# An attention and expert-layer kernel on Trainium2: head outputs transposed by DMA instead of TensorE, with a third early output group

## The diff under test

SyncE issues two transposing DMA transfers for each step, from `bl` straight into `attn_T`, each with 128 partitions by 256 elements of bf16 (64 KB). TensorE's transposes and ScalarE's copies go. VectorE waits for these transfers before it writes a `bl` buffer again. PSUM bank 5 now holds a third early token group: GAPS_END gives 22 filler matmuls to a step where it gave 15, and the order of the banks changes. The parts left out rename bank numbers and waits to match.

```diff
@@ -38,14 +38,14 @@
 
 GAPS = [5, 5, 3, 5, 4, 2, 3, 3]
 LAST_FILL = -(-(len(UNITS) - 2 * NQF) * 32 // sum(GAPS))
-GAPS_END = [3, 3, 2, 2, 1, 1, 2, 1]
+GAPS_END = [4, 4, 2, 3, 2, 2, 3, 2]
 
 D_EARLY = 30
 
 NFULL = 6
 ZC = 3328
 
-BK = [6, 7, 0, 1, 2, 3, 4, 5]
+BK = [6, 7, 5, 0, 1, 2, 3, 4]
 
 
 def _rope_cache(S=4096, Dh=DH, base=10000.0):
...
@@ -299,11 +298,20 @@
         for k in range(3, NTX):
             x_tile(k)
 
+        for i in range(NSTEP):
+            hp, c = i // 4, i % 4
+            e.wait_ge(s_bl, 4 * (i + 1))
+            for h in range(2):
+                e.dma_start_transpose(
+                    out=attn_T[:, 2 * hp + h, 256 * c:256 * c + 256].rearrange("p (a b) -> p a b", a=2),
+                    in_=bl[i & 1][:, h, :, :].rearrange("p a b -> p (a b)")).then_inc(s_tr[i & 1], 16)
+
         def residual(t):
             e.dma_start(out=xre[t & 1][:, :], in_=xb_dram[t * 128:(t + 1) * 128, :]).then_inc(s_xre[t & 1], 16)
 
         e.wait_ge(s_xb, 16 * NT)
-        e.wait_ge(s_at, NSTEP)
+        for p in range(2):
+            e.wait_ge(s_tr[p], 16 * NSTEP)
         residual(0)
         residual(1)
         for t in range(NT):
...
@@ -489,16 +498,6 @@
                                  skip_group_check=True)
             m.then_inc(s_av)
 
-        def at_transposes(i):
-            e.wait_ge(s_bl, 4 * (i + 1))
-            if i >= 1:
-                e.wait_ge(s_ate, i)
-            for h in range(2):
-                for qh in range(2):
-                    n = 2 * h + qh
-                    m = e.transpose(psb[5][:, n * 128:(n + 1) * 128], bl[i & 1][:, h, qh, :], identB[:, :])
-            m.then_inc(s_at)
-
         def o_mm(s, t, d):
 
             p = 4 * s + d // 8
@@ -515,18 +514,19 @@
 
         def o_early(t, d0=0, d1=D_EARLY):
 
-            if t < 2 and d0 == 0:
+            if t < 3 and d0 == 0:
                 e.wait_ge(s_qf, len(UNITS))
             for d in range(d0, d1):
                 if d == 0 or d == 28:
-                    e.wait_ge(s_ate, 56 if d == 0 else 60)
+                    for p in range(2):
+                        e.wait_ge(s_tr[p], 16 * (56 if d == 0 else 60))
                 o_mm(0, t, d)
                 yield
 
-        def o_first_two():
+        def o_first_three():
             for d0, d1 in ((0, 16), (16, D_EARLY)):
-                yield from o_early(0, d0, d1)
-                yield from o_early(1, d0, d1)
+                for t in range(3):
+                    yield from o_early(t, d0, d1)
 
         for j in range(6):
             if j == 0:
@@ -539,7 +539,7 @@
             gaps = GAPS if i < LAST_FILL else GAPS_END
             if i == LAST_FILL:
                 fill(rest, 64)
-                rest = o_first_two()
+                rest = o_first_three()
             if more:
                 scores(i + 1, 0)
             fill(rest, gaps[0])
@@ -554,8 +554,6 @@
             if more:
                 scores(i + 1, 3)
             fill(rest, gaps[4])
-            if i >= 1:
-                at_transposes(i - 1)
             fill(rest, gaps[5])
             if more:
                 scores(i + 1, 4)
@@ -564,13 +562,12 @@
             fill(rest, gaps[7])
             if more:
                 scores(i + 1, 5)
-        fill(rest, 2 * D_EARLY)
-
-
-        fill(o_early(2), D_EARLY)
-        at_transposes(NSTEP - 1)
+        fill(rest, 3 * D_EARLY + 1)
+
+
         fill(o_early(3), D_EARLY)
-        e.wait_ge(s_ate, NSTEP)
+        for p in range(2):
+            e.wait_ge(s_tr[p], 16 * NSTEP)
         for t in range(4):
             for d in range(D_EARLY, 32):
                 o_mm(0, t, d)
...
@@ -794,7 +791,7 @@
                 step(e.scalar_tensor_tensor(at2[qh][:, :], ps[3 + qh][:, 129:257], u12[w][:, qh:qh + 1],
                                             at1[qh][:, :], ALU.mult, ALU.add))
             if h == 0 and i >= 2:
-                e.wait_ge(s_at, i - 1)
+                e.wait_ge(s_tr[i & 1], 32 * (i // 2))
             for qh in range(2):
                 e.wait_ge(s_ch, ch - 1 + qh)
                 e.scalar_tensor_tensor(bl[i & 1][:, h, qh, :], ps[3 + qh][:, 258:386], u4[w][:, qh, 1:2],
@@ -959,26 +956,12 @@
             e.activation(out=sig[i & 1][:, j, :], in_=ps[n % 3], func=AF.Sigmoid, scale=SCALE,
                          bias=kbias_s[:, c * 6 + j:c * 6 + j + 1]).then_inc(s_sig)
 
-        def at_evict(i):
-            hp, c = i // 4, i % 4
-            e.wait_ge(s_at, i + 1)
-            e.activation(out=attn_T[:, 2 * hp:2 * hp + 2, 256 * c:256 * c + 256],
-                         in_=psb[5][:, 0:512].rearrange("p (h q) -> p h q", h=2),
-                         func=AF.Copy).then_inc(s_ate)
-
         e.wait_ge(s_cst, 32)
         for j in range(6):
             sigmoid(0, j)
-        for i in range(NSTEP):
-            if i + 1 < NSTEP:
-                for j in range(4):
-                    sigmoid(i + 1, j)
-            if i >= 1:
-                at_evict(i - 1)
-            if i + 1 < NSTEP:
-                for j in range(4, 6):
-                    sigmoid(i + 1, j)
-        at_evict(NSTEP - 1)
+        for i in range(NSTEP - 1):
+            for j in range(6):
+                sigmoid(i + 1, j)
 
         e.activation(out=lnv[0][:, :], in_=eps_s[:, :], func=AF.Ln)
 
...
```

More of the change, by code:

```diff
@@ L225, in build_program @@
     s_bl = sem("s_bl")
-    s_at = sem("s_at")
-    s_ate = sem("s_ate")
+    s_tr = [sem("s_tr0"), sem("s_tr1")]
     s_pmm = sem("s_pmm")
@@ L601, in router @@
                 e.wait_ge(s_ra, 16)
-            e.wait_ge(s_pev, 56 + 3 + r) if r < 2 else e.wait_ge(s_mg, r - 1)
+            e.wait_ge(s_pev, 56 + 4 + r) if r < 2 else e.wait_ge(s_mg, r - 1)
             for d in range(32):
@@ L609, in mid_transpose @@
             e.wait_ge(s_mg, r + 1)
-            e.wait_ge(s_pev, 56 + 5) if r == 0 else e.wait_ge(s_mte, r)
+            e.wait_ge(s_pev, 56 + 6) if r == 0 else e.wait_ge(s_mte, r)
             e.transpose(psb[2][:, 0:128], midg[r & 1][:, :], identB[:, :]).then_inc(s_mt)
         def b_bank(s, t):
-            return ps[3 + t % 3] if s == 0 else ps[BK[t]]
+            return ps[(5, 3, 4)[t % 3]] if s == 0 else ps[BK[t]]
         def b_mm(s, t, d):
@@ L622, in b_mm @@
                 if s == 0:
-                    e.wait_ge(s_pev, 56 + 6 + t) if t < 3 else e.wait_ge(s_yev, t - 2)
+                    e.wait_ge(s_pev, 56 + (3, 7, 8)[t]) if t < 3 else e.wait_ge(s_yev, t - 2)
                 elif s == 1:
@@ L1024, in z_evict @@
         def z_evict(s, t):
-            bank = ps[3 + t % 3] if s == 0 else ps[BK[t]]
+            bank = ps[(5, 3, 4)[t % 3]] if s == 0 else ps[BK[t]]
             e.wait_ge(s_ymm, 8 * s + t + 1)
```

## The computation

```python
# two batches x 4096 tokens x 4096 features, 32 heads of 128, one K and V head
Q = (ln(x) @ Wq.T); K = ln(x) @ Wk.T; V = ln(x) @ Wv.T     # Q, K rotated (RoPE)
for i in range(0, S, 256):                                  # windows of 512 keys
    attn = sigmoid(Qw @ Kw.T * SCALE); attn = attn / attn.sum(-1)
    wout = attn @ Vw                # the overlap of two windows is blended:
    out = (1 - alpha) * out + alpha * wout
x = x + ln(out.reshape(B, S, 4096) @ Wo.T)
h = ln(x)                           # base layer, plus rank-16 experts, top 2 of 8
x = x + ln(h @ base_W.T + 2.0 * experts(h, softmax_top2(h @ router_W.T)))
```

## The kernel as it stood

| what | before |
|---|---|
| median time | 1730.68 us |
| profiled execution's own time | 1729.31 us |
| its span, slowest core | 1727.6 us |
| TensorE matmuls busy | 1642.7 us (95%) |
| VectorE busy | 734.2 us (42%) |
| ScalarE busy | 565.8 us (33%) |
| TensorE on the chain that ended last | 88% |

### Profiler output for the unedited kernel

How to read it: one execution, slowest core, us unless ns; L and a number is a source line. 1 busy time by engine, 2 the same in 40 slices (tenths; PEclk the granted TensorE clock), 3 DMA queues, 4 the chain that set the end, 5 groups by cost and what they waited for, 6 DMA issues and landing times.

```text
span 1727.6 us, 27476 instructions; the slowest of 8 cores (1720.6 to 1727.6 us)
## 1 busy us (share of the span) xinstructions
PE 1642.7 (95%) x10320; PEld 880.1 (51%) x10320; DVE 734.2 (42%) x1879; ACT 565.8 (33%) x828; POOL 61.5 (4%) x120
## 2 busy tenths in 40 slices
PE   3699999999999999989999999999899999999996
PEld 2576455555555555544444444444564444444764
DVE  3687577677677767762011100117620100111155
ACT  3555444444444444451011100116640100110155
POOL 0000000000000000000000000000000000000000
PEclk9899999999999999999999999999999999999998
DMA  9957343544444422226844444446926444443468
GB/s 247 248 189 164 45 75 64 83 75 67 75 81 67 81 50 50 50 50 130 146 74 73 76 80 80 82 73 202 204 84 119 83 74 76 77 76 74 77 223 312
DMA packets 28448, 183.80 MB, mean 106 GB/s; under 512 B 3616, under 2 KB 4640, under 8 KB 9248
## 3 DMA queue, kind: packets, MB, share of 16 engines
q0 software_dynamic: 15936, 113.35, 38.7%
q1 hardware_dynamic: 12384, 68.71, 11.8%
HBM read 270.23 MB, written 33.55 MB: 176 GB/s over the span
## 4 chain that ended last, share of the span: by engine, by line
PE 88%; DMA 5%; DVE 4%; issue 1%; ACT 1%; DVEq 0%; SPq 0%; ACTq 0%; POOLq 0%
PE ps_all L407 25%; PE ps_all L509 23%; PE ps_all L628 19%; PE ps_all L487 5%; PE ps_all L471 5%; DMA xst<-x_ext 3%; PE ps_all L690 3%; DMA wp<-base_p 2%; PE ps_all L673 2%; PE ps_all L699 2%; PE ps_all L441 1%; PE ps_all L442 1%; PE ps_all L428 1%; DVE y L853 1%; PE ps_all L499 1%
## 5 line engine op out<-in xcount | busy, mean ns | idle before, releaser
L407 PE MATMUL ps_all<-ln1T,wq 128*128 128x512 bf16 x2048 | 522.4, 379 | 1.4 <-DVE rt L739 1.4
L509 PE MATMUL ps_all<-wp,attn_T 128*128 128x512 bf16 x2048 | 450.1, 380 | 1.0 <-DVE rt L739 1.0
L959 ACT ACTIVATE sig<-ps_all,kbias_s 128x512 bf16<-128x512 f32 x384 | 256.0, 686 | 277.5 <-PE ps_all L471 274.5
L628 PE MATMUL ps_all<-wp,ln2T 128*128 128x512 bf16 x1536 | 342.5, 380 | 4.2 <-DMA wp<-base_p 3.4
L509 PEld LDWEIGHTS ps_all<-wp,attn_T 128*128 128x128 bf16 x2048 | 199.5, 98 | 237.4 <-issue 2.0
L407 PEld LDWEIGHTS ps_all<-ln1T,wq 128*128 128x128 bf16 x2048 | 193.0, 98 | 201.4 <-issue 4.4
L628 PEld LDWEIGHTS ps_all<-wp,ln2T 128*128 128x128 bf16 x1536 | 149.6, 98 | 182.5 <-issue 5.9
L880 DVE BATCH_NORM_STATS2 bnz<-zt 128x6 f32<-128x512 bf16 (+1 forms) x56 | 36.3, 655 | 298.5 <-ACT zt L1028 298.5
L988 ACT ACTIVATE y<-ps_all 128x512 bf16<-128x512 f32 x64 | 37.9, 597 | 343.4 <-PE ps_all L509 343.4
L813 DVE BATCH_NORM_STATS2 bny_a<-y 128x6 f32<-128x512 bf16 x32 | 21.9, 692 | 291.8 <-ACT y L988 291.7
L471 PE MATMUL ps_all<-q,kT 128*128 128x512 bf16 x384 | 135.5, 380 | 4.1 <-ACT sig L959 2.4
(11 more groups left out here) (104 smaller groups left out, 1198.2 us busy)
## 6 DMA issues: line engine op xcount, KB each, us to landing
wq<-wq_p POOLq DMA_DIRECT2D x32, 1024.0 KB, 10.6
wp<-wo_p POOLq DMA_DIRECT2D x32, 1024.0 KB, 9.5
wp<-base_p POOLq DMA_DIRECT2D x32, 1024.0 KB, 8.4
xst<-x_ext SPq DMA_DIRECT2D x24, 1024.0 KB, 12.6
out<-ost SPq DMA_DIRECT2D x32, 512.0 KB, 3.0
xb_scratch<-x_ext POOLq DMA_DIRECT2D x8, 1024.0 KB, 18.7
xre<-xb_scratch SPq DMA_DIRECT2D x8, 1024.0 KB, 6.8
x_scratch<-y SPq DMA_DIRECT2D x8, 1024.0 KB, 10.3
```

The source lines that it names most:

```text
L407: m = e.matmul(bank[:, :], wq_s[h % 4][:, d, :], ln1T[:, d, 512 * f:512 * (f + 1)], start=(d == 0), stop=(d == 31))
L509: m = e.matmul(ps[BK[t]][:, :], attn_T[:, d, t * 128:(t + 1) * 128], wp_s[p % 6][:, d % 8, :], start=(d == 0), stop=(d == 31))
L628: m = e.matmul(b_bank(s, t)[:, :], ln2T[:, d, t * 128:(t + 1) * 128], wp_s[p % 6][:, d % 8, :], start=(d == 0), stop=False)
L959: e.activation(out=sig[i & 1][:, j, :], in_=ps[n % 3], func=AF.Sigmoid, scale=SCALE, bias=kbias_s[:, c * 6 + j:c * 6 + j + 1]).then_inc(s_sig)
```

## A guess before measuring

The prediction took TensorE's matmuls to set the attention stage's pace, with VectorE and ScalarE partly idle. It summed 1730.7 - 14.1 - 4 + 1 to about 1714 us, range 1706 to 1732.

## Timing with the edit

New time over old: 1.0181, so slower.

| what | before | after |
|---|---|---|
| median time | 1730.66 us | 1764.05 us (1757.38 to 1992.79) |
| ratio of after to before, 95% interval | | 1.0181 [1.0134, 1.0228] |
| profiled execution's own time | 1729.31 us | 1760.81 us |
| its span, slowest core | 1727.6 us | 1759.1 us |
| spans of the eight cores | 1720.6 to 1727.6 us | 1719.8 to 1759.1 us |

The kernel became slower by 1.8% (1.3% to 2.3%), where 1714 us was forecast.

The account below looks back on a forecast made before the run.

Parts of the forecast that it names:

- The step that failed: Attention steps: two transposing transfers at 3.0 us each fit a 9.39 us step; two blend buffers allow over a step of delay.
- The 14.1 us of transposes taken off TensorE: Attention stage: 64 transpose batches of 0.22 us each leave TensorE, all on the path, gaining 14.1 us.
- The 4 us from the third early output group: End of attention stage: 30 matmuls move into TensorE's 6.1 us of idle gaps, about 1 us stays; 4 us gained.
- The 1 us lost after the last step: After the last attention step: blend plus two transfers lie bare against some 35 matmuls; 1 us lost.
- The named way to slower: Attention steps: serial 6 us transfers, VectorE waits, each step 2.6 us longer, about 1895 us; slower by over 2% given 0.15.

## Looking back

### Why the prediction was wrong

The main cause: GpSimd issues copies of 1 MB from DRAM to DRAM (the residual input) in the attention stage, each right behind a weight load of the same size. Beside six of seven such piles the transposing transfers landed late, after as much as 22.7 us on the slowest core (28.0 us on another), and VectorE had to wait for a blend buffer, 41.4 us in all. With the copies moved out of the stage and nothing else changed, the kernel took 1715.36 us in place of 1764.05 us (0.9914 of the kernel before in place of 1.0181); with them kept in the stage but issued in the gaps between loads, 1717.8 and 1717.0 us. The same move out of the stage, made in the kernel before, gave 1730.63 us, the same as without it.

**The step that failed: "Two at 3.0 us are 6.0 us, inside a step of 9.39 us, and two blend buffers allow over a step of delay."** These are the two transposing transfers of a step, at the time that a plain store of 512 KB took. The size was right for a quiet moment and the median: 2.3 us at least, 3.4 us in the middle. It was taken as if every transfer had it. The slack is real and can be read: the transfers of one step were issued at 306.4 us, and VectorE wanted their buffer at 318.6 us (it waited 7.6 us until 326.2), so 12 us. What counts is the slowest transfer against these 12 us, not the median against a step: the wait that the step put at nothing came to 41.4 us on the slowest core. The page of the kernel before held a hint, unused: the weight loads took a median of 10.6 us from issue to landing, and the copies 18.7 us.

```profile
wq<-wq_p POOLq DMA_DIRECT2D x32, 1024.0 KB, 10.6
...
xb_scratch<-x_ext POOLq DMA_DIRECT2D x8, 1024.0 KB, 18.7
```

The transposing transfers move in small packets (packets under 512 bytes rise from 3,616 to 40,480, by 288 for each of the 128 transfers of 64 KB), and the queue of the loads and copies that they meet moves its 113.35 MB in 15,936 packets, 7.1 KB each on average. The Trainium skill, in "DMA: Bandwidth & Descriptors", section "Queues, rings and completion order", says that each engine takes turns between its queues packet by packet. The trace of the kernel after agrees: from 319 to 324 us 133 packets of the transposing transfers passed beside 132 of a load, and when the load had ended 993 passed in 2 us. With the copies cut into strips of 512 columns (which also spread their issue from 0.51 to 4.08 us) the time fell to 1728.64 us, which agrees in direction; landings up to 20.5 us remained, beside weight loads that had not been cut.

**A wait costs more than its length.** VectorE's waits and the spans go together from core to core. Waits of VectorE in the kernel after (us in all, times, longest), under each core's span:

```profile
core 0 of [0, 1, 2, 3, 4, 5, 6, 7], span 1759.1 us
...
DVE bl L797 <- DMA attn_T<-bl: 41.4, 6, 11.8
...
core 2 of [0, 1, 2, 3, 4, 5, 6, 7], span 1719.8 us
...
DVE bl L797 <- DMA attn_T<-bl: 11.7, 4, 4.8
```

Core 0 waited 29.7 us longer than core 2 and ended 39.3 us later. (The longest wait in all, 43.2 us, was core 4's, with a span of 1753.8 us.) Part of the rest is TensorE's clock: after an idle stretch of 8.5 us the granted clock averaged 0.62 over the next 7 us. The kernel's time is that of the worst core, so the luck of core 2 (1719.8 us, faster than the 1727.6 us it took before) did not help. Its copies landed in 13.1 us in the median between 200 and 700 us, those of core 0 in 17.5 us; why is open.

**The 14.1 us of transposes taken off TensorE: right, somewhat over-sized.** An undisturbed step after the change takes 9.17 us (287.73 to 296.90 us), against 9.39 us before, and the step is the same but for the transposes. From the first weighted values to the first output matmul core 0 took 563.5 us before (185.4 to 748.9) and 553.4 us with the copies moved (184.8 to 738.2): 10.1 us gained in 60 steps, where 0.22 us a step would be 13. Core 5, whose trace holds every one of these matmuls, gained the same 10.1 us (563.4 to 553.3 us): TensorE was busy for 11.9 us less (560.3 to 548.4 us) and idle for 1.8 us more (3.1 to 4.9 us). So over half of the missing 3 us is new idle time.

**The 4 us from the third early output group: near.** In the 36 us around the end of the stage (slowest core of each) TensorE was busy for 29.94 us before and, with the copies moved, for 7.77 + 14.90 + 10.66 = 33.33 us, so 3.4 us of the 6.1 us idle are used. The windows of that kernel:

```profile
735.00:745.00 10.00, 7.77 (x53) 3.85 (x51) 7.36 (x24) 4.25 (x7) 0.53 (x1) 1.00 0.85 130
745.00:760.00 15.00, 14.90 (x104) 8.13 (x104) 8.61 (x36) 7.89 (x12) 0.00 (x0) 1.00 0.28 55
760.00:771.00 11.00, 10.66 (x76) 5.67 (x74) 6.21 (x26) 4.37 (x7) 0.00 (x0) 1.00 0.12 24
```

**The 1 us lost after the last step, while the last transfers land: not there.** With the copies moved, TensorE runs 129 output matmuls from 772.19 us on in 28.00 us, without a gap, past the point where the last transfers are needed.

**The named way to slower was the wrong one.** It had every transfer slow, 6 us each, and every step 2.6 us longer, 1895 us in all. The steps without a wait are shorter than before, and the loss sits in a few waits. The sum without the failed step came out: 1714 us forecast, 1715.36 us measured with the copies moved away. That it came so near is in part luck. Over the first 60 steps 10.1 us were gained where 13 were forecast; from there on the gain was larger than forecast. By 820 us core 0 had loaded the weights of 327 output matmuls where it had loaded 253 before, having begun the attention 0.6 us earlier: 74 matmuls at 28.00 / 129 = 0.217 us are 16.1 us, so 15.5 us were gained in all, and 5.4 us of them after the first 60 steps, where 0.9 + 4 - 1 = 3.9 us were forecast.

### What to carry to other kernels

Before work is moved from an engine to a DMA that others wait for, look at what else is in flight at every one of its issues, and compare its slowest landing, not the median, with the slack of the buffer. Bulk transfers with no deadline are the first thing to move: here their place was worth nothing while no engine waited for a DMA in the loop, and some 46 us once one did (0.9914 against 1.0181 of the kernel before). A further buffer hides part of it (1733.85 us with three), spacing the bulk transfers hides nearly all (1717.0 and 1717.8 us).

### What the runs showed of the hardware that was not expected

A transposing transfer of 64 KB within SBUF landed in 2.3 us at best, but four of them in 10.0 to 19.3 us beside a load and a copy of 1 MB each and the next load. Its small packets passed one for one with the bulk queue's large ones (133 beside 132 in 5 us, then 993 in 2 us once the load had ended), so a transfer of 64 KB waited for most of the megabytes ahead of it. Beside the weight loads alone, with the copies moved away, the longest of all landings was 8.4 to 11.7 us by core. The Trainium skill, in "DMA: Bandwidth & Descriptors", section "Rules for kernel authors", says that a transpose next to ordinary DMAs needs nothing, in a row on streams that corrupt each other's data. Its time is another matter: 19.3 us is eight times 2.3 us.

A wait of VectorE for a DMA came back as lower TensorE clock: the mean granted clock over 300 to 400 us fell to 0.91, with two waits in it, where it was 1.00 with the copies moved away.
